# A decoder layer's attention: inverse norms of keys and values folded into the ReLU's scale and bias, weights times values in single precision

**Trace summary.** The page is one execution under the profiler, slowest core; times in us unless marked ns, Lnnn a source line. Parts: engine busy times, 40 slices in busy tenths (PEclk is TensorE's granted clock), DMA queues, the critical chain, the costliest instruction groups (busy, mean ns, idle before and its releaser), DMA issues.

```text
span 518.8 us, 7557 instructions; the slowest of 8 cores (513.5 to 518.8 us)
## 1 busy us (share of the span) xinstructions
PE 417.4 (80%) x2512; PEld 216.2 (42%) x2512; DVE 404.2 (78%) x778; ACT 296.2 (57%) x634; POOL 271.8 (52%) x297
## 2 busy tenths in 40 slices
PE   1579966878987799997976568589998799999881
PEld 0234433444444434544434333123433365757540
DVE  0659698988979978788697757868899768787973
ACT  2556855739558456464543511447686667757651
POOL 9232646537455365464554430343656668556762
PEclk9888999999989988999898579699999899999998
DMA  7734123250231520200500100016000000000001
GB/s 201 190 99 125 39 73 94 77 147 18 71 112 33 130 71 22 70 24 0 112 0 2 46 17 0 3 52 171 4 1 1 0 1 0 3 1 2 21 21 40
DMA packets 15666, 27.20 MB, mean 52 GB/s; under 512 B 2824, under 2 KB 7304, under 8 KB 15500
## 3 DMA queue, kind: packets, MB, share of 16 engines
q1 hardware_dynamic: 15628, 26.72, 18.9%
HBM read 22.50 MB, written 1.05 MB: 45 GB/s over the span
## 4 chain that ended last, share of the span: by engine, by line
DVE 45%; PE 34%; POOL 8%; issue 5%; ACT 4%; DMA 2%; SPq 0%; POOLq 0%; DVEq 0%; ACTq 0%
PE bank L327 8%; POOL a_rno L627 5%; DVE r_raw L727 5%; DVE r_w L691 5%; PE bank L1663 5%; PE bank L1290 4%; DVE a_ssq L716 3%; DVE r_qk L733 3%; PE bank L1674 3%; DVE c_mx L1467 3%; PE bank L1249 3%; PE bank L410 2%; DVE r_qk L735 2%; DVE r_w L1038 2%; DVE r_w L1047 2%
## 5 line engine op out<-in xcount | busy, mean ns | idle before, releaser
L327 PE MATMUL bank<-r_w,r_x_parts 128*128 128x512 f16 x576 | 145.9, 407 | 8.8 <-DVE r_w L691 7.3
L327 PEld LDWEIGHTS bank<-r_w,r_x_parts 128*128 128x128 f16 x576 | 57.1, 103 | 79.0 <-issue 16.5
L627 POOL TENSOR_TENSOR a_rno<-a_ssq,a_neg_half 128x8 f32<-128x8 f32 (+1 forms) x32 | 47.3, 1480 | 77.2 <-DVE a_ssq L719 77.2
L1437 POOL TENSOR_TENSOR r_v<-r_scores,r_v 128x512 f16<-128x512 f32 x32 | 39.7, 1244 | 42.0 <-ACT r_scores L1361 31.7
L1467 DVE TENSOR_REDUCE c_mx<-bank 128x1 f32<-128x512 f32 x64 | 42.0, 685 | 18.3 <-PE bank L1249 17.9
L410 PE MATMUL bank<-r_wo,r_out_t 128*128 128x512 f16 x192 | 45.9, 389 | 5.3 <-DVE r_out_t L710 5.3
L1663 PE MATMUL bank<-r_ctx,r_w 128*128 128x256 f16 x352 | 45.6, 272 | 3.7 <-DVE r_wo L1834 3.0
L727 DVE TENSOR_TENSOR r_raw<-r_raw,a_rno 128x512 f32<-128x512 f32 x32 | 34.2, 1070 | 16.8 <-POOL a_rno L630 16.5
L691 DVE SCALAR_TENSOR_TENSOR r_w<-r_stage,r_w 128x256 f16<-128x256 f32 x64 | 35.1, 604 | 13.5 <-ACT r_w L486 13.5
L1361 ACT ACTIVATE r_scores<-bank 128x512 f32<-128x512 f32 x64 | 37.5, 595 | 11.4 <-PE bank L1267 11.2
L635 POOL TENSOR_TENSOR r_scores<-r_scores 128x512 f16<-128x512 f32 x30 | 40.5, 1370 | 3.5 <-ACT r_scores L523 3.5
(11 more groups left out here) (170 smaller groups left out, 914.7 us busy)
## 6 DMA issues: line engine op xcount, KB each, us to landing
r_stage<-in_w_qg SPq DMA_DIRECT2D x16, 384.0 KB, 4.0
r_stage<-in_w_kv SPq DMA_DIRECT2D x16, 384.0 KB, 4.4
r_stage<-in_w_o SPq DMA_DIRECT2D x16, 256.0 KB, 2.8
r_stacks<-r_ctx SPq DMA_DIRECT2D x48, 32.0 KB, 1.9
r_stage<-in_gate_up_packed SPq DMA_DIRECT2D x2, 704.0 KB, 8.8
r_wo<-in_down_scales SPq DMA_DIRECT2D x1, 1408.0 KB, 12.5
xs<-in_x SPq DMA_DIRECT2D x2, 512.0 KB, 6.9
r_ctx<-in_ctx SPq DMA_DIRECT2D x4, 256.0 KB, 5.2
```

Of the source, the lines that this page charges most:

```text
L327: ins = nc.tensor.matmul(pp[t][:], xT[a][:, kt, b * T + t * P:b * T + (t + 1) * P], w[k % 2][:, c, kt, kind * 512:(kind + 1) * 512], start ...
L627: nc.gpsimd.tensor_tensor(r, ssq[:, j, 0:heads], neg_half[:, 0:heads], ALU.pow).then_inc(s_pow, 1)
L1437: nc.gpsimd.tensor_tensor(w_lo[:, n % W_RING, :], wgt[:, h % 2, lt, :], w_hi[:, n % W_RING, :], ALU.subtract).then_inc(s_wlo, 1)
```

**Starting point.**

| | before |
|---|---|
| median of 2 runs | 522.33 us (521.09 to 523.57) |
| the profiled execution, its own time | 520.56 us |
| its span, slowest of 8 cores | 518.8 us (all cores 513.5 to 518.8) |
| busy over the span: TensorE, VectorE, ScalarE, GpSimd | 417.4, 404.2, 296.2, 271.8 us |
| busy from 120 to 160 us: TensorE, VectorE, ScalarE, GpSimd | 33.36, 34.78, 26.35, 22.67 us |
| granted TensorE clock, mean of this core | 0.929 |
| TensorE's waits before L374 for VectorE's L764 | 11.7 us in 2 waits |

**Reference program.**

```python
# DIM 512, 16 heads, DK 64, DV 128, 256 tokens a batch; x (16, 256, 512) f32
qg, kv = split_heads(tokens @ Wqg), split_heads(tokens @ Wkv)
queries, gates = qg[..., :DK], qg[..., DK:]
keys, values = kv[..., :DK], kv[..., DK:]
queries, keys, values = l2norm(queries), l2norm(keys), l2norm(values)
sim = einsum('bhid,bhjd->bhij', queries, keys)
r = 1 / (exp(ls_iaw) + 1)                     # one a head
attn = square(relu(1 - r * (1 - sim)))
aggr = einsum('bhij,bhjd->bhid', attn, values)
out = tanh(norm(aggr)) * l2norm(aggr) * tanh(silu(gates)) * exp(ls_hws)
x = layernorm(x + merge_heads(out) @ Wo)
...   # cross attention with ctx, and a feed-forward net with 4-bit weights, each with a layernorm
```

**Change tried.** Keys are no longer normalised: they are split into halves as projected, times 1/8, and the factor 1/norm of each key goes into the scale of the ReLU, which runs along the partitions that hold the keys. Values stay in single precision as projected. Their norm's power -0.25 of the squared sum also goes into scale and bias of the ReLU, so that it is 1/norm after the square. Since these factors differ between the two halves of the keys, each ReLU becomes two of half the width. The squared weights are left in single precision and are multiplied by the values with one pass instead of three. Queries are normalised and split as before.

```diff
@@ -103,8 +103,8 @@
     QK, VC = 2 * HG * DK, HG * DV
     assert QK == VC == 512 and TT == 2 and DV == P and 2 * DK == P and NG == 4 and D == 512
     WS = 64.0
-    AS = 4.0
-    AGS = AS * AS * WS
+    QS = 64.0
+    KS = 8.0
     EPS, LN_EPS = 1e-12, 1e-5
 
...
     qk_n = mem.view("qk", [P, TT, 2, QK], F16)
-    v_n = mem.view("v", [P, 2, TT, 2, VC], F16)
+    val = mem.view("v", [P, 2, TT, VC])
     gate = mem.view("gate", [P, 2, TT, VC])
     qkT = mem.view("scores", [P, 2, QK // P, T], F16)
-    att = mem.view("scores", [P, 2, TT * T], at=4096)
-    att_n = mem.view("scores", [P, 2, 2, 2, TT * T], F16, at=8192)
+    att = mem.view("scores", [P, 2, 2, TT * T], at=4096)
     agg = mem.view("out", [P, 2, TT, 2 * DV])
...
@@ -318,7 +322,9 @@
             if kind == 0:
                 after(pe, s_silu, TT * (s - 1) + t + 1)
             else:
-                pe.wait_ge(s_sq, 4 * s + 2 * (kind - 1) + t + 1)
+                pe.wait_ge(s_raw, 4 * s + 2 * (kind - 1) + t + 1)
+            if kind == 1:
+                pe.wait_ge(s_klo, TT * s + t + 1)
             n = 0
             for kt in range(KT):
...
@@ -363,18 +369,15 @@
         def aggregate(a, pair):
             pe.wait_ge(s_att, 2 * a + pair + 1)
             if pair == 0:
-                pe.wait_ge(s_nat, 4 * a + 4)
+                pe.wait_ge(s_raw, 4 * a + 4)
             after(pe, s_ags, 2 * a + pair)
             for it in range(TT):
                 for e in range(2):
                     h = 2 * pair + e
-                    n = 0
                     for jt in range(TT):
-                        for ap, vp in PASSES:
-                            ins = nc.tensor.matmul(
-                                pv[:, it, e, :], att_n[:, pair, e, ap, jt * T + it * P:jt * T + (it + 1) * P],
-                                v_n[:, a % 2, jt, vp, h * DV:(h + 1) * DV], start=(n == 0), stop=(n == 3 * TT - 1))
-                            n += 1
+                        ins = nc.tensor.matmul(
+                            pv[:, it, e, :], att[:, pair, e, jt * T + it * P:jt * T + (it + 1) * P],
+                            val[:, a % 2, jt, h * DV:(h + 1) * DV], start=(jt == 0), stop=(jt == TT - 1))
...
@@ -490,14 +493,19 @@
 
             j = 2 * kind + t
             act.wait_ge(s_pp, 6 * s + j + 1)
-            after(act, s_nat, 4 * s + j - 1)
-            nc.scalar.activation(raw[:, t, :], pp[t][:], ACT.Copy).then_inc(s_raw, 1)
-
             if kind == 0:
                 after(act, s_ass, 2 * (s - 2) + t + 1)
             else:
                 act.wait_ge(s_ssq, 4 * s + t + 1)
             nc.scalar.activation(sq[:, t, :], pp[t][:], ACT.Square).then_inc(s_sq, 1)
+            if kind == 0:
+                after(act, s_tqk, TT * (s - 1) + t + 1)
+                nc.scalar.activation(qk_n[:, t, HI, HG * DK:QK], pp[t][:, HG * DK:QK], ACT.Copy,
+                                     scale=KS / WS).then_inc(s_khi, 1)
+                after(act, s_nat, TT * (s - 1) + t + 1)
+                nc.scalar.activation(raw[:, t, 0:HG * DK], pp[t][:, 0:HG * DK], ACT.Copy).then_inc(s_raw, 1)
+            else:
+                nc.scalar.activation(val[:, s % 2, t, :], pp[t][:], ACT.Copy).then_inc(s_raw, 1)
 
         def gates(s, t):
             act.wait_ge(s_pp, 6 * s + 4 + t + 1)
@@ -508,19 +516,19 @@
             nc.scalar.activation(g, g, ACT.Tanh).then_inc(s_gate, 1)
 
         def attention(a, pair, gap=no_gap):
+            if pair == 0:
+                act.wait_ge(s_fac, 2 * a + 2)
             act.wait_ge(s_sim, 2 * a + pair + 1)
-            after(act, s_att, 2 * a + pair)
             for e in range(2):
-                h = HG * ORDER[a][0] + 2 * pair + e
-                nc.scalar.activation(att[:, e, :], sim[e][:], ACT.Relu, bias=bias[:, h:h + 1],
-                                     scale=AS / (WS * WS)).then_inc(s_rel, 1)
+                h = 2 * pair + e
+                for jt in range(TT):
+                    at = slice(jt * T, (jt + 1) * T)
+                    ins = nc.scalar.activation(att[:, pair, e, at], sim[e][:, at], ACT.Relu,
+                                               bias=a_bias[:, jt, h:h + 1], scale=a_scale[:, jt, h:h + 1])
+                ins.then_inc(s_rel, 1)
             gap(5)
-            for e in range(2):
-                act.wait_ge(s_rel, 4 * a + 2 * pair + e + 1)
-                nc.scalar.activation(att[:, e, :], att[:, e, :], ACT.Square).then_inc(s_asq, 1)
-            for e in range(2):
-                act.wait_ge(s_asq, 4 * a + 2 * pair + e + 1)
-                nc.scalar.activation(att_n[:, pair, e, HI, :], att[:, e, :], ACT.Copy).then_inc(s_ahi, 1)
+            act.wait_ge(s_rel, 4 * a + 2 * pair + 2)
...
-            heads = 2 * HG if j < 2 else HG
             pool.wait_ge(s_ssm, 4 * s + j + 1)
-            r = rno[:, j, 0:heads]
-            nc.gpsimd.tensor_tensor(r, ssq[:, j, 0:heads], neg_half[:, 0:heads], ALU.pow).then_inc(s_pow, 1)
-            pool.wait_ge(s_pow, 4 * s + j + 1)
-            c = c_qk[:, ORDER[s][0], :, :].rearrange("p a h -> p (a h)") if j < 2 else c_v[:]
-            nc.gpsimd.tensor_tensor(r, r, c, ALU.mult).then_inc(s_rno, 1)
-
-        def attention_low(a, pair):
-            for e in range(2):
-                pool.wait_ge(s_ahi, 4 * a + 2 * pair + e + 1)
-                ins = nc.gpsimd.tensor_tensor(att_n[:, pair, e, LO, :], att[:, e, :], att_n[:, pair, e, HI, :],
-                                              ALU.subtract)
-            ins.then_inc(s_att, 1)
+            after(pool, s_fac, 2 * s)
+            nc.gpsimd.tensor_tensor(rno[:, j, :], ssq[:, j, :], neg_half[:], ALU.pow).then_inc(s_pow, 1)
+            pool.wait_ge(s_pow, TT * s + j + 1)
+            c = c_qk[:, ORDER[s][0], :, :].rearrange("p a h -> p (a h)")
+            nc.gpsimd.tensor_tensor(rno[:, j, :], rno[:, j, :], c, ALU.mult).then_inc(s_rno, 1)
+
+        def key_factors(s):
+
+            pool.wait_ge(s_ssm, 4 * s + 4)
+            nc.gpsimd.tensor_tensor(rv[:], ssq[:, 2:4, 0:HG], neg_quarter[:].rearrange("p (t h) -> p t h", t=TT),
+                                    ALU.pow).then_inc(s_rv, 1)
+            pool.wait_ge(s_rv, s + 1)
+            pool.wait_ge(s_rno, TT * s + 2)
+            h = HG * ORDER[s][0]
+            nc.gpsimd.tensor_tensor(a_scale[:], rv[:], rno[:, 0:2, HG:2 * HG], ALU.mult).then_inc(s_fac, 1)
+            nc.gpsimd.tensor_tensor(a_bias[:], rv[:], bias[:, h:h + HG].unsqueeze(1).broadcast_to([P, TT, HG]),
+                                    ALU.mult).then_inc(s_fac, 1)
 
...
@@ -660,17 +671,12 @@
                 scale_gate(u, 1)
             if proj:
                 norm_scale(s, 0)
-            if attend and proj:
-                attention_low(a, 0)
             gap(0)
             if proj:
                 norm_scale(s, 1)
-            if attend:
-                attention_low(a, 1)
             gap(1)
             if proj:
-                norm_scale(s, 2)
-                norm_scale(s, 3)
+                key_factors(s)
...
@@ -719,20 +725,26 @@
             nc.vector.tensor_scalar(ssq[:, j, 0:heads], ssq[:, j, 0:heads], (EPS * WS) ** 2, None,
                                     ALU.max).then_inc(s_ssm, 1)
 
-        def norm(s, j):
-
-            heads, t = (2 * HG if j < 2 else HG), j % 2
-            dve.wait_ge(s_rno, 4 * s + j + 1)
-            rows = raw[:, t, :]
-            nc.vector.tensor_tensor(rows.rearrange("p (h c) -> p h c", h=heads),
-                                    rows.rearrange("p (h c) -> p h c", h=heads),
-                                    rno[:, j, 0:heads].unsqueeze(2).broadcast_to([P, heads, 512 // heads]),
+        def keys_low(s, t):
+            dve.wait_ge(s_khi, TT * s + t + 1)
+            dve.wait_ge(s_raw, 4 * s + t + 1)
+            nc.vector.scalar_tensor_tensor(out=qk_n[:, t, LO, HG * DK:QK], in0=pp[t][:, HG * DK:QK], scalar=KS / WS,
+                                           in1=qk_n[:, t, HI, HG * DK:QK], op0=ALU.mult,
+                                           op1=ALU.subtract).then_inc(s_klo, 1)
+
+        def norm_queries(s, t):
+
+            dve.wait_ge(s_rno, TT * s + t + 1)
+            dve.wait_ge(s_raw, 4 * s + t + 1)
+            rows = raw[:, t, 0:HG * DK]
+            nc.vector.tensor_tensor(rows.rearrange("p (h c) -> p h c", h=HG), rows.rearrange("p (h c) -> p h c", h=HG),
+                                    rno[:, t, 0:HG].unsqueeze(2).broadcast_to([P, HG, DK]),
                                     ALU.mult).then_inc(s_nrm, 1)
-            dst = qk_n[:, t] if j < 2 else v_n[:, s % 2, t]
-            dve.wait_ge(s_nrm, 4 * s + j + 1)
-            nc.vector.tensor_copy(dst[:, HI, :], rows).then_inc(s_nhi, 1)
-            dve.wait_ge(s_nhi, 4 * s + j + 1)
-            nc.vector.tensor_tensor(dst[:, LO, :], rows, dst[:, HI, :], ALU.subtract).then_inc(s_nat, 1)
+            hi, lo = (qk_n[:, t, part, 0:HG * DK] for part in (HI, LO))
+            dve.wait_ge(s_nrm, TT * s + t + 1)
```

(74 more changed lines are left out.)

**Predicted.** VectorE and TensorE were both taken as near their limit and waiting for each other, with TensorE setting the pace afterwards. 2.5 us off each of seven stages plus 6 to 8 at attention's end: 25 off 522.3, 497 us, range 483 to 512.

**Outcome.** Run time went down by 6.7%.

The kernel after the change takes 485.92 us (median of 11 runs; before, on the same chips, 520.53 us in 10). The ratio is 0.933, with a 95% interval of 0.9312 to 0.9348: 34.6 us less. The forecast was 497 us with a range of 483 to 512 us.

A forecast was written before the change was run, and what follows sets the result against it.

The forecast's parts named there:

- What VectorE would lose: Attention stages: some 10.5 us of VectorE work removed, about 3 us put in its place, so about 7.5 us less a stage.
- That TensorE sets the pace afterwards: Attention stages: once VectorE loses about 7.5 us a stage, TensorE sets the pace.
- The price of single precision: TensorE's products of weights and values: 16 single-precision ones at 0.2 to 0.35 us, 3.2 to 5.6 us a stage against 3.0.
- The rival of 0.5 us a product: Single-precision products and loads cannot overlap, 0.5 us each, and no idle time is left: 534 us; chance of slower 0.03.
- ScalarE's gain of 1 to 2 us a step: Attention stages: ScalarE drops four copies and splits the ReLUs in two, a net gain of 1 to 2 us.
- 2.5 us off each of seven full stages: Attention stages: net gain after TensorE's 0 to 2.6 us of added work and at most 5 us of idle time lost.
- 6 to 8 us at the end of attention: End of attention: 6 to 8 us off, where the chain runs through the weights' split on VectorE and TensorE waits.
- The 11.7 us "in two waits": End of attention: TensorE was said to wait 11.7 us on VectorE's L764, the weights' split, in two waits.

**Why the prediction was right, and where it was short.**

**Main cause.** The kernel fell from 520.5 to 485.9 us because VectorE, whose queue set the pace of the projecting steps, lost 7.5 us of busy time a step, and TensorE sets the pace since. The loss has two parts. VectorE's own instructions became fewer and narrower. And in the kernel before, GpSimd's four subtractions a step for the low half of the attention weights (1.39 us each) had stretched the two multiplies of queries and keys from 0.69 to 1.63 us and their two casts from 0.43 to 1.26 us, 23.0 us over seven steps; they are gone because single-precision weights need no low half. Either part alone gives most of the gain. With these subtractions left out of the old kernel, and nothing taken from VectorE, it took 497.4 us; with as many subtractions on scratch tiles that no engine waits for, 521.9 us. The changed kernel with such scratch subtractions, which keeps most of the stretch (20.5 us), took 492.9 us. The values' and weights' part of the change alone took 488.4 us, the keys' part alone 506.1 us.

The Trainium skill, SBUF — State Buffer, section "Who interferes with whom", has VectorE and GpSimd share one pair of ports that one of them holds for a whole instruction, and names as contending VectorE's instructions with two SBUF inputs and those casts that run in a two-port mode. The trace agrees on which ones suffer: the multiply and the cast that meet a subtraction take 1.63 and 1.26 us instead of 0.69 and 0.43. On the size it shows less than a full block: one multiply began 0.08 us after a GpSimd instruction of about 1.36 us (two in 2.71) and lost 0.94 us, as far as the profile's times for GpSimd, which are rough, can be set against VectorE's.

**What VectorE would lose: right.** The forecast was 7.5 us a step, part of it a stretch by GpSimd that was only supposed. Over six steps VectorE's busy time fell from 177.1 to 132.1 us, 7.5 us each, and the stretch was 3.3 us of that.

**That TensorE sets the pace afterwards: right.** In six steps of 177.0 us TensorE is busy 171.5 us. With weights and values in half precision and one product each, which makes TensorE's work less and leaves ScalarE's instructions as long as they were, the kernel took 471.1 us.

**The price of single precision: inside its bounds, partly by luck.** The forecast was 0.2 to 0.35 us a product, 0 to 2.6 us more a step. From start to start, 24 half-precision products took 1.34 us and the 8 single-precision ones in their place 1.79 us: 0.22 us each and, with two such groups a step, 0.9 us more a step. But the bounds were built on 531 ns for a product with 512 columns. That is one record, and a single-precision product leaves two: it is busy 1.06 us. A quarter of that, 0.27 us, is near what was measured; a quarter of 531 ns is 0.13 us, and a charge for the load of the weights made up for it. The rival of 0.5 us a product, by which the kernel would have got slower, is out by the same 0.22 us.

**ScalarE's gain of 1 to 2 us a step: over-sized, without effect.** Its busy time fell by 0.6 us a step (118.6 to 115.0 us over six). A ReLU of half the width takes 0.61 us where one of full width took 0.69, so splitting four into eight cost nearly all that the four dropped copies gave.

**"2.5 us off each of seven full stages": mis-sized, and this is most of the 11 us by which the time came out lower.** (1.8 of the 11 us are that the kernel before runs in 520.5 us and not in the 522.3 that the sum began with.) A step before was taken for about 31 us with 5 us of idle TensorE. It was 34.5 us (207.0 us for six), with 5.3 us idle, and it went to 29.5 us: 5.0 us each, in six full steps and not seven. Two things were missed. The idle time went nearly whole, 26 of 31.6 us or 4.4 us a step; with 0.9 us for the dearer products that alone makes 3.5 us and not 2.5. And TensorE had also been slow after waits, which the sum had at nothing. Its timeline before (start us, us) shows groups of twelve products behind a wait:

```profile
111.63 0.61 PE L346 MATMUL bank<-ident,r_qk 128*128 128x128 f16 x8 [2.34 <-DVE r_scores L703]
112.07 2.75 PE L327 MATMUL bank<-r_w,r_x_parts 128*128 128x512 f16 x12
...
144.48 0.61 PE L346 MATMUL bank<-ident,r_qk 128*128 128x128 f16 x8 [2.34 <-DVE r_scores L703]
144.92 4.44 PE L327 MATMUL bank<-r_w,r_x_parts 128*128 128x512 f16 x12
...
180.22 1.01 PE L346 MATMUL bank<-ident,r_qk 128*128 128x128 f16 x8 [3.20 <-DVE r_scores L703]
181.03 5.20 PE L327 MATMUL bank<-r_w,r_x_parts 128*128 128x512 f16 x12
187.42 2.75 PE L327 MATMUL bank<-r_w,r_x_parts 128*128 128x512 f16 x12
```

At full clock such a group takes 2.75 us. Four of them in the six steps took 4.44 to 5.20 us, at a granted clock of 0.52 to 0.62 of 2.4 GHz, 7.5 us too much together; with the waits gone only one such group (4.33 us) is left, and the mean granted clock rose from 0.95 to 0.99 of 2.4 GHz. Mostly for this reason TensorE's busy time fell by 3.9 us although its products had got 5.4 us dearer.

**"6 to 8 us at the end of attention": failed.** It came to 1.1 us, for two reasons. The 11.7 us "in two waits" of TensorE for VectorE's split are one wait counted twice, 5.6 us before the product (PE) and 6.1 us before the load of its weights (PEld); after the change the wait is 1.5 us, so 4.1 us were there to win. And these did not shorten the path, since cross attention's first product hangs on another chain: VectorE's layernorm, GpSimd's split of x, and twelve small transfers one behind the other. Timelines of the end of that chain (start us, us), first before, then after:

```profile
284.74 2.63 POOL L1428 TENSOR_TENSOR r_x_parts<-xs,r_x_parts 128x512 f16<-128x512 f32 x2 [1.32 <-ACT r_x_parts L1338]
286.10 7.38 SPq L1217 DMA_DIRECT2D r_raw<-r_x_parts  x12
...
290.28 2.48 PEld L374 LDWEIGHTS bank<-r_v,r_scores 128*128 128x128 f16 x24 [6.11 <-DVE r_scores L764]
290.29 2.74 PE L374 MATMUL bank<-r_v,r_scores 128*128 128x128 f16 x24 [5.63 <-DVE r_scores L764]
...
294.87 0.59 PE L1249 MATMUL bank<-r_stacks,r_raw 96*128 96x512 f16 x1 [0.99 <-issue]
```

```profile
249.15 2.62 POOL L1429 TENSOR_TENSOR r_x_parts<-xs,r_x_parts 128x512 f16<-128x512 f32 x2 [1.32 <-ACT r_x_parts L1339]
250.50 7.54 SPq L1218 DMA_DIRECT2D r_raw<-r_x_parts  x12
...
250.59 3.78 PE L378 MATMUL bank<-r_v,r_scores 128*128 128x128 f32 x16 [1.51 <-ACT r_scores L531]
...
259.44 1.01 PE L1250 MATMUL bank<-r_stacks,r_raw 96*128 96x512 f16 x2 [2.65 <-issue]
```

From GpSimd's split to that product it is 10.1 us before and 10.3 after. That the transfers are what the product waits for is read from their place in time; no run took them away.

**The opening steps**, up to the first transposes and from there to the second, had no term of their own and gave 4.0 us (1.6 and 2.4).

The sum as measured: 4.0 + 30 + 1.1 = 35 us between the spans, against the 25 us forecast. The time lies inside the stated range, near its lower end, also because the term for the end of attention, some 6 us too large, made up for part of what the steps were short of.

**What to carry to other kernels.**

Before pricing a change by the rows of one engine, compare the mean of an instruction with the same form elsewhere in the trace: where a multiply takes 1.63 us and its like 0.69, look for the engine that is at work beside the slow one. Here taking the neighbour's work away (23.1 us) was worth nearly as much as taking the engine's own (27.5 us). Such gains do not add up: each stops where the next engine sets the pace. Where TensorE waits, look at the products behind the gap too, since some of the gap's price may be paid there. Count a wait once where the profile shows it for the product and again for the load of its weights, and a single-precision product once where it shows two records. And a wait at a change of phase is only worth its length if no other chain reaches the next phase at the same time.

**What the runs showed of the hardware.**

- VectorE is stretched by GpSimd work that touches none of its data: on scratch tiles, 38.3 us of GpSimd subtractions lengthened VectorE's multiplies by 12.2 us and its casts by 10.9 us, as the real ones had.
- With half-width instructions the toll hardly fell. In the changed kernel with scratch work, casts of 128x256 went from 0.29 to 1.04 us, multiplies from 0.42 to 0.72 and subtractions from 0.43 to 0.85, 20.5 us in all against 23.0 at full width.
- A 128x128x128 product took 56 ns in half precision (24 in 1.34 us) and 224 ns in single precision (8 in 1.79 us), four times as long, so three half-precision products cost TensorE less than one in single precision.
- ScalarE's ReLU out of PSUM with scale and bias from tiles took 0.61 us at 128x256; with the bias alone from a tile it took 0.69 us at 128x512.
- Not every wait cost clock: before the group at 112.07 us TensorE had waited 2.34 us and the group took 2.75 us; before the one at 144.92 it had waited as long and the group took 4.44 us. What makes the difference stays open here.
